# Start of a one-core vision tower: order of the first loads, scaling of the projection weights in halves, place of the bias-row products, and products that fill TensorE's wait

## The chip, the cores and the metric

The kernel runs on one core of one Trainium2 chip. The metric is the device time of one execution in microseconds (us); the median of several executions is given.

## The reference, cut to what matters

Patches of 64 images are normalised, projected and normalised again, then go through one attention layer and one layer of eight experts. The change lies in the first of these stages:

```
z = _layernorm(patches, ln1_g, ln1_b)                 # 64 x 36 patches of 768 values
z = jnp.einsum('bnp,pe->bne', z, W_proj) + b_proj     # W_proj 768 x 256
z = _layernorm(z, ln2_g, ln2_b)
z = jnp.concatenate([cls, z], axis=1) + pos_emb       # 37 tokens of 256 per image
```

The kernel never forms the first normalised z. It scales the rows of W_proj by ln1_g and takes from each column its mean, so that a product of the raw patches with these weights is already free of the patch mean; the product is later multiplied by the patch's reciprocal deviation, and a row c_row = ln1_b @ W_proj + b_proj is added.

## The kernel before, in words

Five engines run programs of their own, written out in order: TensorE (`pe`), VectorE (`v`), ScalarE (`act`), GpSimd (`pool`) and SyncE (`sp`). They meet at semaphores. Loads and stores are issued on two queues, SyncE's and ScalarE's, each from within its engine's program, so that a load stands behind whatever its engine waits for.

**The start.** SyncE issues colb (all column constants: biases, ln1_g, ln1_b), the first half of W_proj, rowb, tiles_sb (rows of the second normalisation, position and class rows) and const (identity matrix and tables). ScalarE issues the second half of W_proj (the same semaphore, wproj_loaded), xT and x_in of pair 0. TensorE waits for both halves and colb, and makes six products of ln1_b with W_proj in bank 7 (L1364). ScalarE scales W_proj by ln1_g in six steps (L753, w_scaled); it then issues xT and x_in of pairs 1 and 2. TensorE adds the scaled weights over their rows by six products with a matrix of ones (L1369, bank 6). VectorE takes the mean from w_scaled in two halves (L998, w_ready), makes add_rows (L1002) and c_row (L1004), and starts its pipeline.

**Phase 1** then goes over 11 pairs of groups (111 token rows each) in a software pipeline, `phase1(s)`. TensorE: twelve products (L1380), after which come transposes of an earlier pair (L1390). VectorE: x_shift from the sum column of pair s (L975), the reciprocal deviations, z_sb, t_sb, resid of earlier pairs. ScalarE: `round_part(s - 2)`, loads of pair s + 3, squares of pair s (L740). In the same steps `round_part(q)` rounds an expert weight part (raw_part, 512 KB) to a high half (L699), GpSimd makes the low half in place (L577), SyncE stores both (weight_hi L404, weight_lo L406) and loads the next part (L398) when the store of the part four earlier has landed. Nine parts are so treated in phase 1; on ScalarE's program the squares and the loads of x stand behind the rounding, and so behind the part's arrival. After phase 1 come the products of latents and rotated queries and keys, attention, the choice of experts and the expert layer, all in orders that the change leaves alone.

The mean is taken from the weights by:

```
v.scalar_tensor_tensor(w_scaled[:, k:k + 3, 0:DIM], bank[6][:, 0:DIM].unsqueeze(1).broadcast_to([128, 3, DIM]), -1.0 / PATCH_DIM,
                       w_scaled[:, k:k + 3, 0:DIM], ALU.mult, ALU.add).then_inc(S["w_ready"], 1)
```

Of the kernel before, what the change touches and what calls it, by code (L numbers as in the profile page):

```python
# [22 lines left out]
ROWS = PER_GROUP * TOKENS  # L23
# [62 lines left out]
def build(nc, patch_rows, patch_cols, consts, w_proj, rows_pack, row_tiles, wd, wq, wk, wv_o, cols_pack, rope, w_router,  # L86
# [7 lines left out]
    with whole:  # L94
# [142 lines left out]
        def lb(name, shape, dt=f32):  # L237
# [21 lines left out]
            "const_loaded colb_loaded wproj_loaded rows_loaded tiles_loaded weights_loaded part_hi part_lo "  # L259
# [124 lines left out]
        def _(sp):  # L384
            sp.dma_start(colb[:, :], cols_pack).then_inc(S["colb_loaded"], 16)
            sp.dma_start(wproj_sb[:, 0:3, :], w_proj[0:384, :].rearrange("(k p) n -> p k n", p=128)).then_inc(S["wproj_loaded"], 16)
# [29 lines left out]
            load_part(1)  # L416
            sp.dma_start(wd_sb[:, :, :], wd.rearrange("(k p) n -> p k n", p=128)).then_inc(S["late_loaded"], 16)
# [273 lines left out]
        def _(act):  # L691
# [9 lines left out]
            def load_rows(p):  # L701
                act.dma_start(x_in[:, p % X_AHEAD, :, :], patch_rows[p * LOAD_ROWS:(p + 1) * LOAD_ROWS, :]).then_inc(S[f"x_loaded{p % X_AHEAD}"], 16)
# [43 lines left out]
            act.dma_start(wproj_sb[:, 3:6, :], w_proj[384:768, :].rearrange("(k p) n -> p k n", p=128)).then_inc(S["wproj_loaded"], 16)  # L746
# [183 lines left out]
        def _(v):  # L930
# [64 lines left out]
            v.wait_ge(S["w_scaled_c"], 1)  # L995
# [4 lines left out]
            v.wait_ge(S["tiles_loaded"], 16)  # L1000
            v.wait_ge(S["rows_loaded"], 16)
            v.tensor_tensor(add_rows[:, :], tiles_sb[0:ROWS, 1, :], tiles_sb[0:ROWS, 2, :], ALU.add).then_inc(S["rows_ready"], 1)  # L1002
            v.wait_ge(S["c_ps"], 1)
            v.tensor_tensor(c_row[:, :], bank[7][0:ROWS, 0:DIM], b_proj[:, :], ALU.add).then_inc(S["rows_ready"], 1)  # L1004
            v.wait_ge(S["rows_ready"], 2)
# [30 lines left out]
            for s in range(PAIRS + 1):  # L1036
                phase1(s)
                if s == 5:
                    bias_and_router()
# [319 lines left out]
        def _(pe):  # L1359
            mm, tr = pe.matmul, pe.transpose  # L1360
            pe.wait_ge(S["wproj_loaded"], 32)
            pe.wait_ge(S["colb_loaded"], 16)
            for k in range(6):
                ins = mm(bank[7][0:ROWS, 0:DIM], colb[:, 16 + k:17 + k].broadcast_to([128, ROWS]), wproj_sb[:, k, :], start=(k == 0), stop=(k == 5))  # L1364
            ins.then_inc(S["c_ps"], 1)
            pe.wait_ge(S["ones_set"], 2)
            pe.wait_ge(S["w_scaled_c"], 1)
            for k in range(6):
                ins = mm(bank[6][:, 0:DIM], ones_sb[:, :], w_scaled[:, k, 0:DIM], start=(k == 0), stop=(k == 5))  # L1369
            ins.then_inc(S["sums_ps"], 1)  # L1370

# [29 lines left out]
            for s in range(PAIRS):  # L1401
                tokens_in(s)
                if s == 3:
# [336 lines left out]
```

## Time and profile before

| | |
|---|---|
| median of 3 executions | 820.51 us (818.3 to 823.32) |
| the profiled execution | 823.2 us, its span 821.4 us |
| busy TensorE / VectorE / ScalarE / GpSimd | 91% / 69% / 55% / 49% of the span |
| DMA | 153.55 MB, mean 187 GB/s |
| mean granted TensorE clock | 0.958 |

The span goes from the first to the last instruction; the profiled execution's time is 1.8 us longer. In the table "busy" is an average over stages with different limits.

### The profile page before, as it was taken

The page shows a single profiled execution, that of the slowest core. Times are in us where ns is not written, and L with a number is a line of the kernel's source. Part 1 is how long each engine was busy: PE and PEld are TensorE (multiplying, and loading weights), DVE is VectorE, ACT ScalarE, POOL GpSimd, SP SyncE. Part 2 cuts the span into 40 slices and gives each one's busy share as a digit, 9 for nine tenths or more (in the row PEclk, how much of TensorE's full clock was granted, in tenths as well). Part 3 has the DMA queues.
Part 4 walks back from the last instruction along what each step waited for, and adds up shares of the span by engine and source line. Part 5 has one row for each costly group of instructions (what it writes and reads, how often), then busy time and mean ns, then how long its engine had stood idle before and what let it go on. Part 6 is the DMA issues. An engine that isn't in the chain of part 4 may idle for free.

```text
span 821.4 us, 17099 instructions
## 1 busy us (share of the span) xinstructions
PE 748.7 (91%) x4304; PEld 625.1 (76%) x4305; DVE 564.2 (69%) x1566; ACT 454.6 (55%) x934; POOL 403.9 (49%) x440
## 2 busy tenths in 40 slices
PE   4998789879999999899999999997999999999981
PEld 3776545469898888468888888886888888888871
DVE  1685796447788887887676766774667677667762
ACT  1454733337687775455566655564555566656540
POOL 5132346567667663013445545552555455555533
PEclk9998989978999999989999999999999999999995
DMA  9999925877787777555859317547211124741111
GB/s 305 304 357 382 328 97 169 287 247 287 240 261 251 258 230 260 176 198 226 322 161 360 72 28 251 179 146 265 45 26 27 26 33 171 274 139 28 27 22 13
DMA packets 51069, 153.55 MB, mean 187 GB/s; under 512 B 9700, under 2 KB 25188, under 8 KB 44596
## 3 DMA queue, kind: packets, MB, share of 16 engines
q1 hardware_dynamic: 39156, 125.54, 42.5%
q0 software_dynamic: 8448, 11.72, 8.1%
q10 hardware_dynamic: 3392, 15.47, 5.4%
q8 instruction: 27, 0.44, 0.2%
q14 instruction: 46, 0.38, 0.1%
HBM read 98.99 MB, written 48.71 MB: 180 GB/s over the span
## 4 chain that ended last, share of the span: by engine, by line
PE 67%; DMA 12%; DVE 11%; issue 4%; SPq 3%; ACT 2%; POOL 1%; ACTq 0%; DVEq 0%; POOLq 0%
PE banks L1598 9%; PE banks L1600 8%; PE banks L1599 8%; PE banks L1616 5%; PE banks L1617 5%; PE banks L1618 5%; PE banks L1607 4%; DMA weight_lo<-raw_part 4%; PE banks L1463 3%; PE banks L1492 3%; PE banks L1502 3%; DMA raw_part<-expert_weights 3%; DMA up_sb<-weight_hi 2%; PE banks L1380 2%; DMA up_sb<-expert_rows 2%
## 5 line engine op out<-in xcount | busy, mean ns | idle before, releaser
L889 ACT ACTIVATE hid<-banks 128x512 f32<-128x512 f32 x88 | 52.6, 598 | 171.2 <-PE banks L1600 171.1
L1598 PE MATMUL banks<-up_sb,xsT_hi 128*128 x352 | 142.2, 404 | 5.7 <-issue 3.4
L1600 PE MATMUL banks<-up_sb,xsT_lo 128*128 x352 | 137.7, 391 | 0.0
L1599 PE MATMUL banks<-up_sb,xsT_hi 128*128 x352 | 137.6, 391 | 0.0
L577 POOL TENSOR_TENSOR raw_part<-raw_part,hi_part 128x512 fp32r<-128x512 f32 x72 | 90.0, 1270 | 71.0 <-DVE resid L965 37.0
L1276 DVE SCALAR_TENSOR_TENSOR hid<-gate_sb,hid 128x512 f32<-128x512 f32 x88 | 75.3, 855 | 68.9 <-ACT gate_sb L890 67.5
L1616 PE MATMUL banks<-down_sb,hidT_hi 128*128 x352 | 104.2, 296 | 2.7 <-ACT banks L884 2.6
L1617 PE MATMUL banks<-down_sb,hidT_hi 128*128 x352 | 100.5, 286 | 0.0
L1618 PE MATMUL banks<-down_sb,hidT_lo 128*128 x352 | 100.5, 285 | 0.0
L667 POOL TENSOR_TENSOR y_norm<-y_norm,down_sb 128x256 f32<-128x256 f32 x44 | 32.9, 748 | 117.0 <-DVE y_norm L1320 117.0
L675 POOL DMA_INDIRECT out<-y_out,x_token x44 | 70.4, 1599 | 36.7 <-POOL y_out L672 33.9
L1598 PEld LDWEIGHTS banks<-up_sb,xsT_hi 128*128 128x128 f32 x352 | 66.3, 188 | 18.3 <-issue 7.3
L1600 PEld LDWEIGHTS banks<-up_sb,xsT_lo 128*128 128x128 f32 x352 | 66.1, 188 | 14.3
L1599 PEld LDWEIGHTS banks<-up_sb,xsT_hi 128*128 128x128 f32 x352 | 66.4, 189 | 10.7
L1380 PE MATMUL banks<-w_scaled,xT 128*111 128x257 f32 x264 | 62.3, 394 | 11.1 <-DVE z_sb L970 9.9
L1616 PEld LDWEIGHTS banks<-down_sb,hidT_hi 128*128 128x128 f32 x352 | 68.4, 194 | 3.3 <-issue 3.1
L1617 PEld LDWEIGHTS banks<-down_sb,hidT_hi 128*128 128x128 f32 x352 | 68.4, 194 | 0.0
L1618 PEld LDWEIGHTS banks<-down_sb,hidT_lo 128*128 128x128 f32 x352 | 68.2, 194 | 0.0
L1380 PEld LDWEIGHTS banks<-w_scaled,xT 128*111 128x111 f32 x264 | 47.3, 182 | 24.3 <-issue 13.0
L1281 DVE SCALAR_TENSOR_TENSOR hidT_lo<-banks,hidT_hi 128x512 fp32r<-128x512 f32 x88 | 60.0, 682 | 1.7 <-ACT hidT_hi L895 1.6
L654 POOL DMA_INDIRECT xs<-x_rows,x_token x40 | 43.4, 1085 | 30.7 <-POOL x_token L652 26.9
L877 ACT ACTIVATE banks<-up_sb 128x512 f32 x88 | 55.4, 629 | 4.5 <-issue 4.5
(219 smaller groups left out, 1711.1 us busy)
## 6 DMA issues: line engine op xcount, KB each, us to landing
raw_part<-expert_weights SPq DMA_DIRECT2D x36, 512.0 KB, 6.1
weight_hi<-hi_part SPq DMA_DIRECT2D x36, 512.0 KB, 5.1
weight_lo<-raw_part SPq DMA_DIRECT2D x36, 512.0 KB, 4.1
up_sb<-weight_hi SPq DMA_DIRECT2D x12, 1024.0 KB, 7.2
up_sb<-weight_lo SPq DMA_DIRECT2D x12, 1024.0 KB, 10.1
up_sb<-expert_rows SPq DMA_DIRECT2D x8, 1024.0 KB, 14.2
x_in<-patch_rows ACTq DMA_DIRECT2D x11, 672.0 KB, 10.3
xT<-patch_cols ACTq DMA_DIRECT2D x11, 666.0 KB, 9.2
```

Of the source, the lines that this page charges most:

```text
L577: ins = pool.tensor_tensor(part.bitcast(f32r), part, hi_part[:, q % HI_BUFFERS, i * 512:(i + 1) * 512].bitcast(f32), ALU.subtract)
L675: pool.indirect_dma_start(out=out, out_offset=bass.IndirectOffsetOnAxis(ap=x_token[:, buf, :], axis=0), in_=y_out[:, par, :], in_offset=No ...
L877: A(bank[2 * c][:, :], up_sb[:, ds(at + U_BIAS_UP, 512)].bitcast(f32), ACT.Copy)
L1276: v.scalar_tensor_tensor(hid[:, c, :], gate_sb[:, c, :], 1.0, hid[:, c, :], ALU.add, ALU.mult).then_inc(S["hid_ready"], 1)
L1281: v.scalar_tensor_tensor(hidT[1][:, par, 4 * c:4 * c + 4, :], bank[4 + c][:, :].rearrange("p (k n) -> p k n", k=4), 0.5, hidT[0][:, par, 4 ...
L1380: ins = mm(bank[2 * par + i][0:ROWS, 0:ZCOLS], xT[:, s % X_AHEAD, i, k, :], w_scaled[:, k, :], start=(k == 0), stop=(k == 5))
L1598: mm(dst, xsT[0][:, par, k, :], up_weight(e, t, 0, at, 512), start=False, stop=True, skip_group_check=True)
L1599: mm(dst, xsT[0][:, par, k, :], up_weight(e, t, 1, at, 512), start=False, stop=True, skip_group_check=True)
L1600: ins = mm(dst, xsT[1][:, par, k, :], up_weight(e, t, 0, at, 512), start=False, stop=True, skip_group_check=True)
L1616: mm(y_bank, hidT[0][:, par, k, :], down_weight(e, 0, k * DIM, DIM), start=False, stop=True, skip_group_check=True)
L1617: mm(y_bank, hidT[0][:, par, k, :], down_weight(e, 1, k * DIM, DIM), start=False, stop=True, skip_group_check=True)
L1618: ins = mm(y_bank, hidT[1][:, par, k, :], down_weight(e, 0, k * DIM, DIM), start=False, stop=True, skip_group_check=True)
```

## The change

SyncE's first transfer is now its half of W_proj; colb comes second. Before it issues rowb and tiles_sb, SyncE waits until both halves have landed. const moves behind the second weight part. The halves have semaphores of their own (wproj_loaded, wproj_more). ScalarE scales its own half first (k = 3, 4, 5), then SyncE's, each step with a count of its own on w_scaled_c, and issues x_in of pair 0 behind the scalings and no longer ahead. TensorE makes 14 products of the matrix of ones with itself into bank 5, which nobody reads, then each product of the sums as soon as its weights are scaled; the six products of the bias row follow the twelve products of pair 0. VectorE makes add_rows and c_row behind phase1(0).

```
             sp.dma_start(wproj_sb[:, 0:3, :], ...).then_inc(S["wproj_loaded"], 16)      # was second
             sp.dma_start(colb[:, :], cols_pack).then_inc(S["colb_loaded"], 16)
+            sp.wait_ge(S["wproj_loaded"], 16)
+            sp.wait_ge(S["wproj_more"], 16)
             sp.dma_start(rowb[:, :], ...)
             sp.dma_start(tiles_sb[:, :, :], row_tiles)
-            sp.dma_start(const[:, :], consts).then_inc(S["const_loaded"], 16)
...
             load_part(1)
+            sp.dma_start(const[:, :], consts).then_inc(S["const_loaded"], 16)
...
             load_cols(0)
-            load_rows(0)
             act.wait_ge(S["colb_loaded"], 16)
             A(table_end[0:1, 0:1], colb[0:1, 0:1], ACT.Sqrt, scale=0.0)
-            act.wait_ge(S["wproj_loaded"], 32)
-            for k in range(6):
-                ins = A(w_scaled[:, k, 0:DIM], wproj_sb[:, k, :], ACT.Copy, scale=colb[:, 10 + k:11 + k])
-            ins.then_inc(S["w_scaled_c"], 1)
+            act.wait_ge(S["wproj_more"], 16)
+            for k in (3, 4, 5):
+                A(w_scaled[:, k, 0:DIM], wproj_sb[:, k, :], ACT.Copy, scale=colb[:, 10 + k:11 + k]).then_inc(S["w_scaled_c"], 1)
+            act.wait_ge(S["wproj_loaded"], 16)
+            for k in (0, 1, 2):
+                A(w_scaled[:, k, 0:DIM], wproj_sb[:, k, :], ACT.Copy, scale=colb[:, 10 + k:11 + k]).then_inc(S["w_scaled_c"], 1)
+            load_rows(0)
...
+            pe.wait_ge(S["ones_set"], 1)
+            for _ in range(14):
+                mm(bank[5][:, 0:128], ones_sb[:, :], ones_sb[:, :], start=True, stop=True)
             pe.wait_ge(S["ones_set"], 2)
+            for i, k in enumerate((3, 4, 5, 0, 1, 2)):
+                pe.wait_ge(S["w_scaled_c"], i + 1)
+                ins = mm(bank[6][:, 0:DIM], ones_sb[:, :], w_scaled[:, k, 0:DIM], start=(i == 0), stop=(i == 5))
             ins.then_inc(S["sums_ps"], 1)
...
                 tokens_in(s)
+                if s == 0:
+                    rows_of_bias()      # the six products that were L1364
```

SyncE's queue at the start of the program, before:

```order
L385 DMA colb<-cols_pack 128x24
L386 DMA wproj_sb<-w_proj 128x3x256
L387 DMA rowb<-rows_pack 128x512
L388 DMA tiles_sb<-row_tiles 128x768
L389 DMA const<-consts 128x1353
L398 DMA raw_part<-expert_weights 128x1024 [waits w_ready]
L414 DMA wvo_sb<-wv_o 128x3x256
```

and now:

```order
L385 DMA wproj_sb<-w_proj 128x3x256
L386 DMA colb<-cols_pack 128x24
L389 DMA rowb<-rows_pack 128x512 [waits wproj_more,wproj_loaded]
L390 DMA tiles_sb<-row_tiles 128x768
L399 DMA raw_part<-expert_weights 128x1024 [waits w_ready]
L415 DMA wvo_sb<-wv_o 128x3x256
L416 DMA wr_sb<-w_router 128x2x8
L399 DMA raw_part<-expert_weights 128x1024
L418 DMA const<-consts 128x1353
```

The half of W_proj stands first, rowb and tiles_sb behind a wait, const behind two weight parts.

TensorE from its first product to the second pair, before:

```order
L1364 MATMUL banks<-wproj_sb,colb 111x256 [waits colb_loaded,wproj_loaded]
L1364 MATMUL banks<-wproj_sb,colb 111x256 x5
L1369 MATMUL banks<-w_scaled,ones_sb 128x256 [waits w_scaled_c,ones_set]
L1369 MATMUL banks<-w_scaled,ones_sb 128x256 x5
L1380 MATMUL banks<-w_scaled,xT 111x257 [waits w_ready,xT_loaded0]
```

and now:

```order
L1370 MATMUL banks<-ones_sb 128x128 [waits ones_set]
L1370 MATMUL banks<-ones_sb 128x128 x13
L1374 MATMUL banks<-w_scaled,ones_sb 128x256 [waits w_scaled_c,ones_set]
L1374 MATMUL banks<-w_scaled,ones_sb 128x256 [waits w_scaled_c] x5
L1391 MATMUL banks<-w_scaled,xT 111x257 [waits w_ready,xT_loaded0]
L1391 MATMUL banks<-w_scaled,xT 111x257 x2
L1391 MATMUL banks<-w_scaled,xT 111x257 [waits w_ready]
L1391 MATMUL banks<-w_scaled,xT 111x257 x8
L1380 MATMUL banks<-wproj_sb,colb 111x256 [waits colb_loaded]
L1380 MATMUL banks<-wproj_sb,colb 111x256 x5
L1391 MATMUL banks<-w_scaled,xT 111x257 [waits xT_loaded1]
```

The six products with colb moved from in front of the sums to between pair 0 and pair 1; 14 products without a load to wait for stand first.

ScalarE at the start, before:

```order
L746 DMA wproj_sb<-w_proj 128x3x256
L705 DMA xT<-patch_cols 128x1332
L702 DMA x_in<-patch_rows 112x1536
L750 ACT_TABLE_LOAD
L750 ACTIVATE table_end<-colb 1x1 [waits colb_loaded]
L753 ACTIVATE w_scaled<-wproj_sb,colb 128x256 [waits wproj_loaded]
L753 ACTIVATE w_scaled<-wproj_sb,colb 128x256 x5
L705 DMA xT<-patch_cols 128x1332
```

and now:

```order
L748 DMA wproj_sb<-w_proj 128x3x256
L707 DMA xT<-patch_cols 128x1332
L751 ACT_TABLE_LOAD
L751 ACTIVATE table_end<-colb 1x1 [waits colb_loaded]
L754 ACTIVATE w_scaled<-wproj_sb,colb 128x256 [waits wproj_more]
L754 ACTIVATE w_scaled<-wproj_sb,colb 128x256 x2
L757 ACTIVATE w_scaled<-wproj_sb,colb 128x256 [waits wproj_loaded]
L757 ACTIVATE w_scaled<-wproj_sb,colb 128x256 x2
L704 DMA x_in<-patch_rows 112x1536
L707 DMA xT<-patch_cols 128x1332
```

The load of x_in of pair 0 moved behind three waits and the scalings.

## Rows read from the trace of the kernel before

**Rows 1.** The page: busy time of TensorE; DMA in 40 slices of the span.
```profile
PE 748.7 (91%) x4304; PEld 625.1 (76%) x4305; DVE 564.2 (69%) x1566; ACT 454.6 (55%) x934; POOL 403.9 (49%) x440
...
DMA  9999925877787777555859317547211124741111
```
**Rows 2.** Chain that ended last, 0 to 40 us: start us, us, what.
```profile
1.25 8.49 DMA wproj_sb<-w_proj
...
9.79 5.46 PE banks L1364 x12
15.25 2.82 PE banks L1369 x12
...
18.20 0.97 DVE w_scaled L998
...
19.31 10.67 PE banks L1380 x48
...
37.98 12.05 DMA weight_lo<-raw_part
```
**Rows 3.** The same chain, 30 to 125 us.
```profile
50.92 17.19 DMA weight_lo<-raw_part
68.13 12.77 DMA raw_part<-expert_weights
```
**Rows 4.** Windows: stretch, length, busy of each engine, granted clock, DMA share, GB/s.
```profile
2.50:20.00 17.50, 8.96 (x27) 6.79 (x28) 1.80 (x3) 3.83 (x8) 9.50 (x1) 1.00 1.03 351
20.00:30.00 10.00, 10.00 (x47) 7.79 (x45) 4.03 (x21) 2.36 (x6) 0.00 (x0) 1.00 0.90 280
30.00:81.00 51.00, 44.72 (x202) 35.23 (x203) 37.22 (x158) 27.62 (x56) 15.02 (x12) 0.93 1.03 360
...
103.00:110.00 7.00, 6.09 (x18) 3.03 (x16) 6.83 (x18) 1.19 (x3) 1.76 (x2) 1.00 0.00 0
```
**Rows 5.** Waits, 40 to 95 us: who waited for whom, us in total, times, longest.
```profile
ACT hi_part L699 <- DMA raw_part<-expert_weights: 15.5, 5, 4.7
```
**Rows 6.** DMA, 0 to 20 us: GB/s in 40 slices; issues, KB, us to landing.
```profile
GB/s 0 0 0 33 27 203 389 386 430 411 407 416 403 254 256 270 279 266 264 275 289 383 411 433 422 407 437 384 426 356 319 319 275 320 384 394 447 369 283 332
...
wproj_sb<-w_proj ACTq DMA_DIRECT2D x1, 384.0 KB, 3.5
wproj_sb<-w_proj SPq DMA_DIRECT2D x1, 384.0 KB, 8.5
...
colb<-cols_pack SPq DMA_DIRECT2D x1, 12.0 KB, 2.4
```
**Rows 7.** The page's DMA issues over the whole span.
```profile
raw_part<-expert_weights SPq DMA_DIRECT2D x36, 512.0 KB, 6.1
weight_hi<-hi_part SPq DMA_DIRECT2D x36, 512.0 KB, 5.1
weight_lo<-raw_part SPq DMA_DIRECT2D x36, 512.0 KB, 4.1
...
x_in<-patch_rows ACTq DMA_DIRECT2D x11, 672.0 KB, 10.3
xT<-patch_cols ACTq DMA_DIRECT2D x11, 666.0 KB, 9.2
```
**Rows 8.** Timeline of TensorE: start us, us, line, out<-in, count.
```profile
15.04 3.01 PE L1369 MATMUL banks<-w_scaled,ones_sb 128*128 128x256 f32 x12
...
42.70 5.45 PE L1380 MATMUL banks<-w_scaled,xT 128*111 128x257 f32 x24
...
89.09 5.44 PE L1380 MATMUL banks<-w_scaled,xT 128*111 128x257 f32 x24 [3.60 <-DVE z_sb L970]
```
**Rows 9.** Timeline, 0 to 45 us: TensorE's weight loads, ScalarE's queue and scalings.
```profile
9.79 0.35 ACTq L705 DMA_DIRECT2D xT<-patch_cols  x1
9.79 4.71 PEld L1364 LDWEIGHTS banks<-wproj_sb,colb 128*111 128x111 f32 x12 [9.46 <-DMA wproj_sb<-w_proj]
...
11.38 0.90 ACT L753 ACTIVATE w_scaled<-wproj_sb,colb 128x256 f32<-128x256 f32 x2
```

More of the change, by code:

```diff
@@ L258, in build @@
         S = {n: sem(n) for n in (
-            "const_loaded colb_loaded wproj_loaded rows_loaded tiles_loaded weights_loaded part_hi part_lo "
+            "const_loaded colb_loaded wproj_loaded wproj_more rows_loaded tiles_loaded weights_loaded part_hi part_lo "
             "zeroed mv_set ones_set "
@@ L384, in _ @@
         def _(sp):
+            sp.dma_start(wproj_sb[:, 0:3, :], w_proj[0:384, :].rearrange("(k p) n -> p k n", p=128)).then_inc(S["wproj_loaded"], 16)
             sp.dma_start(colb[:, :], cols_pack).then_inc(S["colb_loaded"], 16)
[L386 removed]
+            sp.wait_ge(S["wproj_loaded"], 16)
+            sp.wait_ge(S["wproj_more"], 16)
             sp.dma_start(rowb[:, :], rows_pack[0:2 * DIM].partition_broadcast(128)).then_inc(S["rows_loaded"], 16)
             sp.dma_start(tiles_sb[:, :, :], row_tiles).then_inc(S["tiles_loaded"], 16)
[L389 removed]
             def part_of(dram, q):
@@ L994, in _ @@
             v.wait_ge(S["ones_set"], 2)
-            v.wait_ge(S["w_scaled_c"], 1)
+            v.wait_ge(S["w_scaled_c"], 6)
             v.wait_ge(S["sums_ps"], 1)
@@ L999, in _, with rows_of_sums @@
                                        w_scaled[:, k:k + 3, 0:DIM], ALU.mult, ALU.add).then_inc(S["w_ready"], 1)
[L1000 to L1005, printed above, removed]
+            def rows_of_sums():
+                v.wait_ge(S["tiles_loaded"], 16)
+                v.wait_ge(S["rows_loaded"], 16)
+                v.tensor_tensor(add_rows[:, :], tiles_sb[0:ROWS, 1, :], tiles_sb[0:ROWS, 2, :], ALU.add).then_inc(S["rows_ready"], 1)
+                v.wait_ge(S["c_ps"], 1)
+                v.tensor_tensor(c_row[:, :], bank[7][0:ROWS, 0:DIM], b_proj[:, :], ALU.add).then_inc(S["rows_ready"], 1)
+                v.wait_ge(S["rows_ready"], 2)
             def bias_and_router():
@@ L1037, in _ @@
                 phase1(s)
+                if s == 0:
+                    rows_of_sums()
                 if s == 5:
@@ L1360, in _, with rows_of_bias @@
             mm, tr = pe.matmul, pe.transpose
[L1361 to L1365, printed above, removed]
+            pe.wait_ge(S["ones_set"], 1)
+            for _ in range(14):
+                mm(bank[5][:, 0:128], ones_sb[:, :], ones_sb[:, :], start=True, stop=True)
             pe.wait_ge(S["ones_set"], 2)
-            pe.wait_ge(S["w_scaled_c"], 1)
-            for k in range(6):
-                ins = mm(bank[6][:, 0:DIM], ones_sb[:, :], w_scaled[:, k, 0:DIM], start=(k == 0), stop=(k == 5))
+            for i, k in enumerate((3, 4, 5, 0, 1, 2)):
+                pe.wait_ge(S["w_scaled_c"], i + 1)
+                ins = mm(bank[6][:, 0:DIM], ones_sb[:, :], w_scaled[:, k, 0:DIM], start=(i == 0), stop=(i == 5))
             ins.then_inc(S["sums_ps"], 1)
+            def rows_of_bias():
+                pe.wait_ge(S["colb_loaded"], 16)
+                for k in range(6):
+                    ins = mm(bank[7][0:ROWS, 0:DIM], colb[:, 16 + k:17 + k].broadcast_to([128, ROWS]), wproj_sb[:, k, :], start=(k == 0), stop=(k == 5))
+                ins.then_inc(S["c_ps"], 1)
             def tokens_in(s):
@@ L1402, in _ @@
                 tokens_in(s)
+                if s == 0:
+                    rows_of_bias()
                 if s == 3:
```

2 lines of the change are left out of this document (1 added, 1 removed).

## The prediction

> **What bounds the kernel now.** I read the page first, then the chain that ended last, then the load of the DMA engines in stretches. TensorE is busy 91% of the span [rows 1], but the first eighth is another matter: there the DMA slices stand at 9, and only later do they fall. The chain begins with SyncE's half of the projection weights, which lands at 9.7 us, goes through twelve passes of the bias row (5.46 us), twelve of the sums (2.82), VectorE's first half of the mean (0.97) and reaches the first token product at 19.31 us [rows 2]. These are the steps that the change shortens. The same chain then leaves the compute engines at 37.98 us for a store of 12.05 us, and goes on through a store of 17.19 us and the load of a weight part of 12.77 us, which lands at 80.9 us [rows 2, 3]. ScalarE waited for such parts 15.5 us in five waits, with its squares and loads of x behind them [rows 5]. So phase 1 has two clocks: the compute pipeline, and the DMA engines.
>
> The DMA engines are full. Their share is 1.03 from 2.5 to 20 us and from 30 to 81 us; only 20 to 30 us shows 0.90 [rows 4]. I take 1.03 for full. One pair needs 672 + 666 KB of x and three times 512 KB of a part [rows 7], 2874 KB or 2.94 MB. At the 360 GB/s of 30 to 81 us [rows 4] that is 8.2 us. Pairs 4 to 10 started at 42.70 and 89.09 us [rows 8]: 46.4 us for six, 7.7 us each, while the twelve products take 5.45 us. The pipeline is slower than its products by about what the transfers ask. From 103 to 110 us the share is 0.00 [rows 4]: phase 1's transfers have run out, and everything behind depends on when the engines get there. A shift at 103 us should go to the end unchanged, since no order or amount of work behind it is touched.
>
> **The start, part by part.** *Landing of the weights.* ScalarE's half, first in its queue, landed 3.5 us after its issue, at 4.3 us; SyncE's, behind colb and issued at 1.25 us, took 8.5 us [rows 6]. The slices of half a microsecond add up to 0.73 MB at 4.5 us and 0.94 MB at 5.0 us [rows 6]; the two halves are 0.79 MB. Both first in their queues land between 4.3 and 5.5 us; I take 5.
>
> *colb.* It landed in 2.4 us, at 3.2 us [rows 6]. Now it stands behind 384 KB while xT stands behind the other half. It can't land before about 4 us; at the latest it lands when both halves, xT and colb (1.48 MB) have moved, which the slices reach at 6.5 us; with 0.5 us as my estimate for what follows the last byte, 7. ScalarE's first activation needs it, and all scalings. I take the late end, 6.6, since SyncE's half of before crept beside the larger rows of x in the same way.
>
> The Trainium skill, page "DMA: Bandwidth & Descriptors", section "Queues, rings and completion order", says that each DMA engine goes round its queues packet by packet, so colb's small packets would each wait for one of xT's; by strict order of issue colb would land near 4.5 us. The trace's 8.5 us against 3.5 us for equal halves fits the former, and the sum below comes out alike, because the sums wait for the filling products by then.
>
> *Scaling.* Six steps took from 9.77 to 12.28 us [rows 9], 0.42 us each: now 6.7 to 9.2 us. *Filling products.* Twelve passes of 256 columns took 5.25 us when TensorE had stood idle before, 0.44 us each, and 0.25 us each right after, at L1369 [rows 2, 8]; the granted clock's row says 1.00 for both [rows 4], yet the two paces are as 1.2 GHz to 2.4 GHz. A fp32 product is two passes here; 14 products of 128 columns are 28 passes of 0.22 us at the slow pace, 6.2 us, from 1.1 to 7.3 us. Bounds: 3.5 us at the fast pace, and 11 us if each pass costs its weight load instead (4.71 us for twelve, 0.39 us each [rows 9]). I take 7.3, by the row of the same shape of operands.
>
> *Sums.* Six products at the fast pace are 3.0 us [rows 8]: 7.3 to 10.4 us. The last scaling at 9.2 us plus one product gives 9.7, so the products decide. Then 0.15, 0.97 and 0.14 us as before [rows 2]: first token product at 11.7 us in place of 19.31, **7.6 us earlier**. Without the filling the sums would run at 0.88 us each and end at 12.
>
> *Bias row.* The six products now follow pair 0 at the fast pace, 12 x 0.24 = 2.9 us, and stand ahead of pair 1. Pair 1 ends at 11.7 + 5.35 + 2.9 + 5.35 = 25.3 us in place of 30.0 us. The **compute pipeline gains 4.7 us**: 7.6 less 2.9. VectorE's c_row waits for these products at about 20 us; behind that wait stands only phase1(1), whose other condition, the squares of pair 0, comes at about the same time, since x_shift follows pair 0 at about 17.2 us. No charge.
>
> *New waits of SyncE.* Behind the two waits stand rowb and tiles_sb, wanted at about 17 us and issued at 5; no charge. const, moved behind two parts, is wanted behind pair 3, at about 37 us; it is issued at about 14 us. No charge there, but its 0.69 MB now stand ahead of the third weight part.
>
> **What the DMA engines make of it.** All that must move before the part that lands at 80.9 us is the same set as before: all x, the weights, the parts and stores ahead of it. const is in it either way. What changes is the time in which the engines had less to do. Before: 10 us at 0.90 in place of 1.03, that is 1.3 us. That hole came because the weight parts waited for w_ready (20 us) when the first loads had run out; now they are asked for at 12.5 us, when 4 MB of x, rowb and tiles_sb still queue. So it closes: -1.3 us. New holes: xT, colb and the halves have moved at 6.4 us; rowb is issued at 5.0, and the first issues, at 0.8 us (colb's landing at 3.2 less its 2.4), needed until 2.5 us before bytes flowed in number [rows 6], 1.7 us: data from 6.7 us. A hole of 0.3 us. x_in of pair 0 is issued when ScalarE has seen its waits, at about 6.8, data from 8.5; rowb and tiles_sb, 0.65 MB, last until 8.4. 0.1 us. Sum: -1.3 + 0.4 = **-0.9 us**. If bytes and not the busy share are what counts, 280 against 360 GB/s over 10 us [rows 4] leave 0.8 MB, 2.2 us: -1.8 us. The remaining 3.8 us of the compute gain become longer waits for the weight parts: 15.5 us before, about 19 now. Behind the part at 80.9 us come 22 us of pipeline that don't change.
>
> The same page, section "Where 436 GB/s comes from", gives about 358 GB/s as what HBM grants a core; the 360 GB/s over 51 us agree with it, and by that rule the -1.8 us would hold. Its "Issuing engines are not separate DMA queues" says that two queues save only issue time, which speaks against this change beyond its first microseconds.
>
> The profiled execution (823.2 us, span 821.4) would become 822.3; against the median of 820.51, which is 2.7 lower, I forecast **819.6 us**, and 818.0 to 820.5 for this case.
>
> **Rivals.** *A: the gain passes.* The part loads, stores and x all shift by the compute gain because packets are served faster where both queues always have work, or because the stalls come from the order of the stores and not from the load. For it: TensorE was busy all of 20 to 30 us [rows 4], and in short slices the engines moved 430 GB/s and more [rows 6]. Against: share 1.03 over 51 us. Its time: 820.5 - 4.7 = 815.8; up to -6.7 (813.8) if the filling products end before the scalings. Chance 0.25.
>
> *B: slower.* ScalarE's issues stand behind its scalings. If they are held until these have run (9.2 us), and not merely given to the engine, x_in and the four loads behind it bring data from 10.9 us, while rowb and tiles_sb end at 8.4: a hole of 2.5 us in place of 0.1, and the sum is -1.3 + 0.3 + 2.5 = +1.5 us: 822.0. It decides from a hole of 1 us on. Against: before, the issue of xT came at 9.79 us, before the scalings ended at 12.28 [rows 9]. If in addition x, running 4.7 us ahead, takes shares from the parts in SyncE's queue, with const before the third, another 1 to 2 us: 823.5. Chance 0.2.
>
> *C: the start doesn't come early.* colb at 7 and filling products at the pace of weight loads (to 12.1 us) put the sums at 15.1 and the first token product at 16.3; compute gains 0.1 us, and the DMA hole of 20 to 30 us closes by half: 820 us. Chance 0.1.
>
> The forecast keeps 0.45. The rows of A's far end and of B's give the range 814.5 to 823.0. One per cent, 8.2 us, is about what a measurement of this kernel can tell from no change; even the whole 7.6 us at the first token product is less. Only an unforeseen shift, such as other stretches at the half clock in later phases (the mean is 0.93 in 30 to 81 us [rows 4]), gets there: faster 0.05, same 0.91, slower 0.04.
>
> **What would show it.** In the new profile: both halves landed by 5.5 us; filling products until 7 to 8 us; first token product between 11 and 13 us; the bias row's passes at 0.25 us behind pair 0; DMA share near 1.03 in 20 to 30 us; ScalarE's waits for raw_part near 19 us; the last products of pair 10 (89.09 us before) about 1 us earlier, and everything behind by the same amount. The forecast is wrong if pair 10 starts at 84 to 85 us (A), or later than 90 us with a hole between 8 and 11 us (B). It would also be wrong if the share is well under 1 between 30 and 60 us, for then the transfers had room which I deny them.

## The result: slower by 1.1 to 1.4%, and the rows of the changed kernel

The changed kernel took 827.55 us (median of 4 executions, 824.81 to 830.79), the kernel before 819.4 us (median of 4, 809.65 to 823.32). The ratio of their times is 1.0143, with a 95% interval of [1.0097, 1.0190]; timed once more on another occasion it was 1.0112 [1.0043, 1.0181]. All ratios in this text leave out executions over 1.5% above the fastest of the same kernel, so that they differ a little from the quotient of the medians, which is 1.0099 here and 1.0089 the second time. The forecast was 819.6 us, at most 823. The profiled execution took 828.65 us, its span 826.9 us against 821.4.

TensorE's start went as foretold, and a little better. The timeline of TensorE in the changed kernel (start us, us, line, what, count; in brackets the idle time before and its releaser):

```profile
1.12 5.59 PE L1370 MATMUL banks<-ones_sb 128*128 128x128 f32 x28 [1.12 <-DVE w_scaled L936]
6.54 2.76 PE L1374 MATMUL banks<-w_scaled,ones_sb 128*128 128x256 f32 x12
10.55 5.44 PE L1391 MATMUL banks<-w_scaled,xT 128*111 128x257 f32 x24 [1.25 <-DVE w_scaled L1002]
15.82 2.75 PE L1380 MATMUL banks<-wproj_sb,colb 128*111 128x256 f32 x12
...
46.30 7.33 PE L1391 MATMUL banks<-w_scaled,xT 128*111 128x257 f32 x24 [7.99 <-DMA const<-consts]
...
91.76 5.44 PE L1391 MATMUL banks<-w_scaled,xT 128*111 128x257 f32 x24 [0.51 <-DVE z_sb L974]
98.72 2.91 PE L1432 MATMUL banks<-work,wd_sb 128*128 128x407 f32 x8
```

The first token product is at 10.55 us instead of 19.31 [rows 2], 8.8 us earlier (7.9 us earlier than the mean of four profiles of the kernel before, 17.8 to 19.3). Pair 4 begins at 46.30 us instead of 42.70 and pair 10 at 91.76 instead of 89.09 [rows 8]. So between 16 and 46 us the pipeline loses 12.4 us, 8.0 of them in one wait for const. The last row is the first product with wd, behind phase 1's pipeline. I call its start **the end of phase 1**: 98.72 us here and 98.9 us in the second profile of the changed kernel, 95.1, 94.9, 91.8 and 90.4 us (mean 93.05) in four profiles of the kernel before. Of the 9 to 12 us that the executions take longer by the ratios, 5.8 us are there by then. In the means of the same profiles the first product of the expert layer is 7.1 us late, its last product 7.4 us and the end of the span 8.2 us.

The issues of SyncE, in the timeline of its queue (us, length of the issue itself):

```profile
5.58 0.33 SPq L389 DMA_DIRECT2D rowb<-rows_pack  x1
...
13.23 0.44 SPq L418 DMA_DIRECT2D const<-consts  x1
...
14.19 6.47 SPq L420 DMA_DIRECT2D wq_sb<-wq  x1
20.70 3.02 SPq L421 DMA_DIRECT2D wk_sb<-wk  x1
23.77 7.81 SPq L422 DMA_DIRECT2D router_row<-rows_pack  x1
31.62 4.89 SPq L423 DMA_DIRECT2D rope_sb<-rope  x1
36.56 10.16 SPq L399 DMA_DIRECT2D raw_part<-expert_weights  x1
46.76 2.73 SPq L405 DMA_DIRECT2D weight_hi<-hi_part  x1
```

A first issue takes 0.3 to 0.5 us. From 14.19 us on SyncE stands in its issues, 35 us in six of them. The load of the third weight part is issued in full at 46.7 us; it has landed ten microseconds later, when ScalarE rounds it. The chain of work that ended last, 0 to 130 us, runs through these held issues (L420 to L423, 22 us) and this load; TensorE's wait for const isn't on it:

```profile
14.19 6.47 SPq L420
20.70 3.02 SPq L421
23.77 7.81 SPq L422
31.62 4.89 SPq L423
36.56 20.08 DMA raw_part<-expert_weights
```

ScalarE's timeline at that part, and its waits (0 to 110 us: who for whom, us, times, longest):

```profile
56.66 1.06 ACT L701 ACTIVATE hi_part<-raw_part 128x1024 fp32r<-128x1024 f32 x1 [11.58 <-DMA raw_part<-expert_weights]
...
ACT hi_part L701 <- DMA raw_part<-expert_weights: 21.3, 3, 11.6
```

In the kernel before the same ten issues stand between 20.05 and 25.74 us, none longer than 0.8 us:

```profile
22.42 0.51 SPq L418 DMA_DIRECT2D wq_sb<-wq  x1
22.97 0.50 SPq L419 DMA_DIRECT2D wk_sb<-wk  x1
23.51 0.64 SPq L420 DMA_DIRECT2D router_row<-rows_pack  x1
24.20 0.78 SPq L421 DMA_DIRECT2D rope_sb<-rope  x1
25.02 0.72 SPq L398 DMA_DIRECT2D raw_part<-expert_weights  x1
```

and its ScalarE rounds the third part at once:

```profile
44.59 1.04 ACT L699 ACTIVATE hi_part<-raw_part 128x1024 fp32r<-128x1024 f32 x1
```

What the DMA engines moved, in windows of the changed kernel (stretch, length, busy of TensorE, its weight loads, VectorE, ScalarE, GpSimd, granted clock, DMA share, GB/s):

```profile
0.00:50.00 50.00, 37.52 (x165) 30.17 (x167) 21.69 (x86) 15.60 (x34) 16.40 (x11) 0.90 0.98 272
...
6.00:12.00 6.00, 4.75 (x26) 3.86 (x25) 2.56 (x3) 2.29 (x6) 6.00 (x1) 1.00 0.92 200
12.00:20.00 8.00, 8.00 (x39) 6.46 (x38) 2.57 (x14) 2.36 (x6) 0.00 (x1) 1.00 1.03 304
20.00:30.00 10.00, 9.21 (x42) 6.87 (x40) 5.92 (x24) 3.10 (x6) 0.72 (x1) 1.00 1.04 282
30.00:50.00 20.00, 10.68 (x42) 8.09 (x42) 10.43 (x44) 6.24 (x13) 4.26 (x4) 0.75 1.04 291
50.00:81.00 31.00, 25.19 (x111) 19.75 (x110) 17.38 (x75) 17.64 (x34) 9.53 (x8) 0.89 1.02 374
```

and of the kernel before:

```profile
0.00:50.00 50.00, 38.14 (x164) 29.95 (x166) 22.59 (x95) 19.29 (x41) 18.93 (x13) 1.00 0.96 311
...
6.00:12.00 6.00, 2.21 (x5) 1.69 (x6) 0.00 (x0) 2.23 (x6) 6.00 (x1) 1.00 1.04 315
12.00:20.00 8.00, 6.75 (x23) 5.10 (x22) 1.80 (x3) 0.28 (x1) 0.00 (x1) 1.00 1.03 367
30.00:50.00 20.00, 19.18 (x92) 15.36 (x93) 16.54 (x71) 12.92 (x26) 7.51 (x6) 1.00 1.03 328
50.00:81.00 31.00, 25.54 (x112) 19.86 (x111) 20.68 (x87) 14.70 (x32) 7.51 (x6) 0.89 1.02 380
```

From 12 to 50 us the share is 1.03 to 1.04, and under it the changed kernel moves 304, 282 and 291 GB/s. The kernel before moved 367 GB/s in the first of these windows and 328 in the last; in the middle one, 20 to 30 us, this profile of it moved 280 at a share of 0.90 [rows 4], its three other profiles 325 to 361. From 50 us on both move alike. Over 50 us the four profiles of before moved 311, 321, 325 and 331 GB/s (mean 322), the changed kernel 272. 50 us times the 50 GB/s between them is 2.5 MB, and at the 374 GB/s of the stretch behind that is 6.7 us, about what phase 1 lost (an estimate). In 30 to 50 us TensorE is busy 10.68 us instead of 19.18. In its wait for const, 38.3 to 46.3 us, the granted clock fell: its mean there is 0.60, then 0.50 (the lower of its two levels, 1.2 GHz) to 50 us, and pair 4's products took 7.33 us instead of 5.45; from 50 to 60 us it is 0.99.

The DMA view of 0 to 20 us (GB/s in 40 slices) has the hole between 6.5 and 9.0 us (64 to 156), and its list of issues (KB, us from issue to landing; of the first 60 us) shows what is slow:

```profile
GB/s 0 0 0 25 125 236 301 385 379 455 343 437 267 64 74 90 119 156 266 373 252 258 285 203 293 289 415 407 431 317 262 233 229 266 301 265 272 265 280 337
...
const<-consts SPq DMA_DIRECT2D x1, 676.5 KB, 33.0
...
wproj_sb<-w_proj SPq DMA_DIRECT2D x1, 384.0 KB, 4.3
wproj_sb<-w_proj ACTq DMA_DIRECT2D x1, 384.0 KB, 4.7
...
wvo_sb<-wv_o SPq DMA_DIRECT2D x1, 384.0 KB, 19.6
...
wd_sb<-wd SPq DMA_DIRECT2D x1, 256.0 KB, 32.8
```

### The profile page after: what moved, and what is told of

Same layout as the page of the kernel before. It is cut to its first block, busy times and chain, and to the rows that moved or that the text cites. A ratio compares the mean times of both kernels' runs of the same rounds, so it can differ in the third digit from the quotient of the medians.

```text
span 826.9 us, 17156 instructions
## 1 busy us (share of the span) xinstructions
PE 752.4 (91%) x4332; PEld 629.4 (76%) x4333; DVE 565.5 (68%) x1566; ACT 454.7 (55%) x934; POOL 404.7 (49%) x440
## 4 chain that ended last, share of the span: by engine, by line
PE 60%; DMA 13%; DVE 10%; SPq 7%; issue 5%; POOL 2%; ACT 2%; ACTq 0%; POOLq 0%; DVEq 0%
PE banks L1611 9%; PE banks L1613 8%; PE banks L1612 8%; DMA raw_part<-expert_weights 5%; PE banks L1629 5%; PE banks L1630 4%; PE banks L1631 4%; PE banks L1620 4%; PE banks L1476 2%; DMA up_sb<-weight_hi 2%; DMA x_rows<-x 2%; PE banks L1505 2%; PE banks L1515 2%; SPq L439 2%; DMA up_sb<-expert_rows 2%
## 5 line engine op out<-in xcount | busy, mean ns | idle before, releaser
L1391 PE MATMUL banks<-w_scaled,xT 128*111 128x257 f32 x264 | 64.5, 403 | 17.3 <-DMA const<-consts 8.0
L1620 PE MATMUL banks<-const,hid 128*128 128x128 f32 x352 | 53.3, 274 | 5.4 <-DVE hid L1283 5.4
```

The lines of the kernel that those rows point to most:

```text
L1391: ins = mm(bank[2 * par + i][0:ROWS, 0:ZCOLS], xT[:, s % X_AHEAD, i, k, :], w_scaled[:, k, :], start=(k == 0), stop=(k == 5))
L1620: ins = tr(bank[4 + c][:, k * 128:(k + 1) * 128], hid[:, c, k * 128:(k + 1) * 128], ident)
```

## The experiments

Ratios are to the kernel before, timed alongside on the same chip, with a 95% interval. Timed together were 1 to 4, 5 to 8, 9 to 12, 15 and 16, and 17 and 18; ratios of different groups are compared only by way of the kernel before. The profile's numbers are of one execution each. "Held" is said of an issue of SyncE that takes more than 1 us.

**1. const fifth again.** The changed kernel with one line back in its place:

```
 sp.dma_start(tiles_sb[:, :, :], row_tiles)
+sp.dma_start(const[:, :], consts)      # and not behind load_part(1)
```

> The changed kernel, with the load of const back in its old place behind tiles_sb. Theory X (crowding: SyncE's loads are asked for at 11 us, beside ScalarE's loads of x, both get slow, SyncE can't place its issues, and the third weight part lands at 56.7 us): const still has to move, now further ahead; TensorE's wait of 8.0 us for const goes, but the third part lands at 50 us or later and pair 10 starts less than 2 us earlier than the 91.8 us of the changed kernel. Theory Y (const itself: TensorE stands 8 us for the identity matrix and everything follows): pair 10 starts at about 84 us, and the kernel is at the time before or up to 4 us under it.

1.0047 [1.0013, 1.0081], 820.1 us. TensorE's wait for const is gone, phase 1 ends at 96.5 us. But 0.5% is left, the third part is still rounded only at 52.34 us, and pair 10 begins at 90.43 us, as the first theory had it and not the second.

**2. Parts asked for later.** SyncE waits for the first pair's products before the first part:

```
 sp.wait_ge(S["w_ready"], ...)
+sp.wait_ge(S["z_ps"], 1)
```

> The changed kernel, with SyncE waiting for the products of pair 0 (about 16 us) before it issues the first weight part and all behind it. Theory X: x of pairs 1 and 2 then moves alone, near 400 GB/s; SyncE's issues of wq to rope take under 1 us each again, the third part lands at about 45 us or earlier, and the kernel gains 4 us or more on the changed one. Theory Y: const comes 5 us later still, TensorE waits for it as long or longer, and the kernel is as slow as the changed one or slower. Theory Z (the DMA engines' total sets the end): 4 us less of work for them at the start cost up to 4 us.

1.0081 [1.0043, 1.0119], 823.49 us. Phase 1 ends at 96.4 us, the wait for const is 2.31 us, and issues are still held (wq 7.05 us, router_row 7.93). Neither theory fits alone: the wait for const got shorter and the issues stayed held. Later by one pair isn't late enough to part the two queues.

**3. The small loads behind the parts.** wd, wq, wk, router_row and rope, about 1 MB (2.9 us of issues in the kernel before) and all unused in phase 1, go from ahead of the third part to behind part 3:

```
-sp.dma_start(wd_sb ...); (wq_sb ...); (wk_sb ...); (router_row ...); (rope_sb ...)
 ...
+if q == 3:  # the same five
```

> The changed kernel, with the loads of wd, wq, wk, router_row and rope behind the fourth weight part's stores instead of ahead of the third part. Theory X: what blocks SyncE is this row of small packets in its queue ahead of the third part; without it the third part lands before 40 us, and the kernel is 6 us or more faster than the changed one, so under the one before. Theory Y: const stands where it stood, 2 parts and wvo ahead of it, TensorE's wait stays near 8 us and no more than 2 us are won. Theory Z: the same bytes before the end of phase 1, at most 2 us.

1.0070 [1.0036, 1.0104], 823.13 us. Up to 60 us no issue of SyncE took over 0.6 us; behind the loads' new place, at 72 to 80 us, three took 1.28, 2.62 and 3.73 us. So the holding comes with the row of loads and moves with it. Yet const still lands late (TensorE waits 7.81 us), the third part is rounded at 49.96 us and phase 1 ends at 98.6 us: with no issue held in the first 60 us a loss of 0.7% remains, and the 6 us that the first theory promised didn't come.

**4. No filling products.**

```
-for _ in range(14):
-    mm(bank[5][:, 0:128], ones_sb[:, :], ones_sb[:, :], start=True, stop=True)
```

> The changed kernel without the 14 filling products. All theories: the sums run at the slow pace, end some 2.5 us later (12 in place of 9.3 us) and the first token product starts at about 13 us. Under X and Z this is hidden behind the transfers: the time stays within 2 us of the changed kernel, and may fall a little because SyncE's loads are asked for later. If the first products set the end, it would be 2 to 5 us slower.

1.0071 [1.0040, 1.0103], 822.52 us. TensorE's timeline of this kernel, its sums and first token product:

```profile
6.24 5.46 PE L1371 MATMUL banks<-w_scaled,ones_sb 128*128 128x256 f32 x12 [6.24 <-ACT w_scaled L754]
...
12.94 5.44 PE L1388 MATMUL banks<-w_scaled,xT 128*111 128x257 f32 x24 [1.25 <-DVE w_scaled L1002]
```

Without the filling, the sums' twelve passes take 5.46 us instead of 2.76, as 1.2 GHz to 2.4, and the first token product comes 2.4 us later. That costs the kernel nothing that can be measured: the changed kernel, not timed alongside here, stood at 1.0143 [1.0097, 1.0190] and 1.0112 [1.0043, 1.0181], if anything above. An earlier start is worth nothing here.

**5. The changed kernel again**, beside 6 to 8, without an edit.

> The changed kernel once more, on the chip of the next three. All theories: 1.0 to 1.9% slower than the one before (ratio 1.0143 with 1.0097 to 1.019 before), SyncE's issues of wq to the third part held up for 25 to 35 us in sum, TensorE's wait for const 6 to 9 us.

1.0112 [1.0043, 1.0181], 825.22 us; end of phase 1 at 98.9 us, const waited for 8.03 us. The loss repeats, and in its size.

**6. The loads of before under the compute of after.** No wait of SyncE before rowb, const fifth, x_in of pair 0 ahead of the wait for colb; filling, halves and bias row as changed:

```
-sp.wait_ge(S["wproj_loaded"], 16); sp.wait_ge(S["wproj_more"], 16)
 ...
+sp.dma_start(const[:, :], consts)      # fifth
 ...
 load_cols(0)
+load_rows(0)                           # and not behind the scalings
```

> The changed kernel with the order of the loads almost as before: SyncE doesn't wait before rowb, const stands fifth, and ScalarE issues x_in of pair 0 ahead of the scalings. What is left of the change is W_proj ahead of colb, the halves, the filling products and the bias row behind pair 0. Theory X (crowding): the first token product at 10.5 to 13 us, and SyncE's loads still asked for at 11 us beside x, so its issues are still held up and the kernel is 0.3 to 0.8% slower than the one before. Theory H (the hole between 6 and 10 us is the loss, where the changed kernel moved 0.8 MB less): all of the loss goes, and the kernel is within 0.2% of the one before or faster.

1.0009 [0.9970, 1.0049], 816.48 us, end of phase 1 at 92.6 us. The whole loss is gone and nothing is gained, with the first token product at 10.45 us. Windows of this kernel:

```profile
6.00:12.00 6.00, 4.75 (x25) 3.85 (x24) 2.66 (x3) 2.22 (x6) 6.00 (x1) 1.00 1.00 344
...
0.00:50.00 50.00, 42.21 (x192) 34.43 (x194) 23.28 (x95) 15.60 (x34) 16.42 (x11) 0.97 0.99 318
```

The 50 us are back at the bytes of before, though wq is held 3.78 us, router_row 7.70 us and the third part 8.79 us, and though the third part is rounded only at 50.98 us. The changed kernel, timed alongside (5), was 1% slower than this. The loss is in the loads' order, not in the compute part of the change, and held issues (some 30 us of them here) don't make it by themselves.

**7, 8 and 11. 6 with the parts later, and with the small loads late too.** 7 is 6 with SyncE waiting for two pairs' products (`sp.wait_ge(S["z_ps"], 2)`) before the first part; 8 is 7 with the five loads of experiment 3 behind part 3; 11 is 8 once more, with more executions.

> The one before this, with SyncE also waiting for the products of pair 1 (about 22 us) before the first weight part and all behind it, so that they are asked for as late as before the change (20 us). Theory X: no issue is held up over 1 us, the third part lands by 42 us, and the kernel is 3 us or more faster than the last and within 0.3% of the one before. Theory H: the same time as the last, or slower by the part loads' delay.

> As the last, with wd, wq, wk, router_row and rope loaded behind the fourth part's stores. Theory X: the row of small packets no longer stands between the first parts and the stores; phase 1 ends 2 to 4 us earlier than in the kernel before, which it beats by 0.2 to 0.5%. Theory Z (the engines' total sets the end): within 1 us of the last one.

> The kernel with the old loads, SyncE held until the products of pair 1 and the later-used weights behind the fourth part's stores, in more rounds. If its profile is right (span 812.6), it is 0.2 to 0.6% faster than the one before; its former ratio was 1.0001 with 0.9957 to 1.0045, so the gain may be nothing.

7: 1.0037 [1.0000, 1.0075]. 8: 1.0001 [0.9957, 1.0045]. 11: 0.9997 [0.9971, 1.0023]. In 7 issues are still held (the third part 4.61 us) and the third part is rounded at 48.8 us, against the expectation. In 8 no issue is held up to 60 us (at 66 us, behind the small loads, one takes 5.86), the third part is rounded at 41.2 us, and from 30 to 50 us more is moved than in any profile of the kernel before (328 to 346 GB/s):

```profile
30.00:50.00 20.00, 17.99 (x87) 14.52 (x88) 15.71 (x67) 12.70 (x24) 7.51 (x6) 1.00 1.02 377
```

Phase 1 ends at 90.5 us (8) and 90.9 us (11), in the range of before (90.4 to 95.1), and the times agree with that: the gain that was expected of them didn't come.

**9, 13 and 14. The kernel before against itself**, to see what of its profile is chance.

> The kernel before, unchanged, for a second profile of it. All theories: the ratio to itself is 1.000, within its interval. The profile shown of before lies 4 us above the median of its executions; a second one should tell how much of the differences between single profiles behind 110 us (up to 6 us in the attention and expert stages) is chance.

> The kernel before once more, for its profile alone. The two so far reach the first product with wd (the end of phase 1 for TensorE) at 95.1 and 94.9 us, the two of the changed kernel at 98.7 and 98.9, yet variants that reach it at 90.5 to 92.6 us are timed no faster than before. If the kernel before often reaches it at 91 to 93 us, those equal times are explained, and the loss of the changed kernel in phase 1 is 6 us and not 3.8.

> As the last: a fourth profile of the kernel before. Between 90 and 96 us if phase 1 varies from execution to execution, 94.5 to 95.5 if not.

9: 1.0023 [0.9994, 1.0053], so that a kernel against itself came out at 0.2%. Ends of phase 1 at 94.9, 91.8 and 90.4 us. The window from 20 to 30 us, first in 9, then in 14:

```profile
20.00:30.00 10.00, 10.00 (x46) 7.81 (x46) 4.03 (x20) 2.76 (x7) 0.00 (x0) 1.00 1.00 325
```

```profile
20.00:30.00 10.00, 10.00 (x46) 7.80 (x45) 3.92 (x20) 3.24 (x8) 0.00 (x0) 1.00 1.04 361
```

The share was 1.00, 1.02 and 1.04 in these three and 0.90 in the profile that I predicted from: the hole which the forecast closed for its gain stood in one of four executions of this kernel.

**10. const late alone.** 6 with const behind the second part, so the changed kernel with x_in and SyncE's wait put back:

> The changed kernel without SyncE's wait before rowb and with x_in of pair 0 issued ahead of the scalings, but const left behind the second weight part. It differs by const's place alone from the kernel that came out at 1.0009. Theory C (const's place costs most: TensorE waits for the identity matrix behind pair 3, and 0.69 MB more stand ahead of the third part when the engines are slow): TensorE's wait for const 6 to 8 us again, 1.006 to 1.010 of the kernel before. Theory H (the hole at 6 to 12 us costs most): 1.000 to 1.004.

1.0039 [1.0006, 1.0071], 819.99 us. The 6 to 12 us window is full (352 GB/s), const lands early enough that no wait for it is long, and the third part is issued for 9.42 us and rounded at 51.33. Phase 1 ends at 93.5 us, in the range of the kernel before. A late const alone costs some 0.3 to 0.4%, which is hardly more than the 0.2% of the kernel before against itself in the same group (9).

**12. Padded rows.** 8 with the rows of patch_rows 6336 bytes apart and not 6144, to test whether the slowness of two loading queues is that of rows at an even distance:

```
-patch_rows[p * LOAD_ROWS:(p + 1) * LOAD_ROWS, :]
+patch_rows[p * LOAD_ROWS:(p + 1) * LOAD_ROWS, 0:2 * PATCH_DIM]   # array padded by 48 values a row
```

> As the last, but the rows of patch_rows in memory are 6336 bytes apart in place of 6144; the same bytes are loaded. Theory P (loads of x_in are slow, 280 to 310 GB/s while xT alone moves at 400, because rows at multiples of 1 KB from each other collide in memory): x_in lands 1 to 3 us earlier and the rate in 12 to 30 us rises over 350 GB/s. Otherwise (the rate is set by how many loads run at once) nothing changes by more than 3%.

1.0023 [0.9993, 1.0053]. 12 to 30 us, first of 12 and then of 11:

```profile
12.00:30.00 18.00, 17.24 (x80) 13.60 (x78) 8.36 (x37) 4.52 (x11) 0.01 (x1) 1.00 0.96 318
```

```profile
12.00:30.00 18.00, 17.16 (x80) 13.51 (x78) 8.44 (x38) 4.62 (x12) 0.01 (x1) 1.00 0.99 322
```

192 bytes more from row to row change nothing. Other distances weren't tried.

**15. x_in first.** The changed kernel, with x_in of pair 0 ahead of the wait for colb:

```
 load_cols(0)
+load_rows(0)                           # and not behind the scalings
```

> The changed kernel with x_in of pair 0 issued ahead of the scalings, as before; SyncE's wait and const's late place stay. Theory H1 (SyncE's wait makes the hole): the engines move under 250 GB/s in 6 to 12 us and the kernel stays at 1.008 to 1.014. Theory H2 (x_in's place makes the hole): 330 GB/s or more there, and 1.003 to 1.006, as with const late alone (1.0039).

1.0049 [1.0014, 1.0084], 819.92 us, end of phase 1 at 94.1 us. Window and TensorE's wait for const:

```profile
6.00:12.00 6.00, 4.58 (x22) 3.54 (x21) 2.72 (x3) 2.15 (x6) 6.00 (x1) 1.00 1.01 351
```

```profile
44.27 7.74 PE L1391 MATMUL banks<-w_scaled,xT 128*111 128x257 f32 x24 [6.27 <-DMA const<-consts]
```

The hole of 6 to 12 us is filled, 351 GB/s instead of 200, by that one line, as the second theory had it. The four other profiles with x_in behind the scalings, SyncE's wait and the changed compute part (1 to 3 and 5) have 263, 249, 212 and 211 GB/s there, so the depth of the hole varies, but none comes near 351.

**16. The loads' order alone.** The kernel before, with only the order and the waits of the loads as changed; scalings, sums and bias row in the old order, so that the first token product is at 14.28 us.

> The kernel before with the loads of the changed one alone: W_proj ahead of colb, SyncE's wait for both halves, const behind the second part, x_in of pair 0 behind the scalings. Bias row first, no halves, no filling products. Theory L (the order of loads is the loss, the compute part is worth a little or nothing): 1.007 or more. Theory E (the loss comes from asking early, which the compute part makes possible): the first token product at 16 us or later, SyncE's issues seldom held up, and 1.000 to 1.005.

1.0040 [1.0002, 1.0077], 820.35 us; end of phase 1 at 94.8 us, the wait for const 3.49 us, the window of 6 to 12 us at 263 GB/s. The time is the second theory's, but issues are held all the same (wq 5.63 us, the third part 9.58). So the order of the loads costs something without the early start too, but less than with it. With the first token product at 14.28, 12.94 (4) and 10.55 us the ratios are 1.0040, 1.0071 and 1.0112 to 1.0143: the earlier this order starts, the more it seems to lose, though the intervals overlap.

**17 and 18. The small loads late**, in 6 (17) and in the kernel before (18), without holding anything else.

> The changed kernel with the old order of the first loads (as the variant at 1.0009) and wd, wq, wk, router_row and rope loaded behind the fourth part's stores; SyncE isn't held. Theory X (the row of small packets behind the first parts is what holds SyncE's issues up): no issue is held up over 2 us, phase 1 ends at 88 to 91 us for TensorE (before: 90.4 to 95.1), and the time is 0.994 to 0.999 of the kernel before. If the engines' total load sets the end: 1.000 within 0.3%, as with SyncE held (0.9997).

> The kernel before with nothing changed but wd, wq, wk, router_row and rope loaded behind the fourth part's stores. It tells what the later place of 1 MB is worth without the early start. Theory X: SyncE isn't held up in the kernel before, so nothing is won, 0.998 to 1.002. If it is the 1 MB less ahead of the parts that counts: phase 1 ends 2 to 3 us earlier, 0.996 to 0.998.

17: 1.0014 [0.9987, 1.0042]; 18: 1.0015 [0.9987, 1.0043], its phase 1 ending at 92.3 us. 17 has no held issue up to 60 us and four of 1.8 to 2.2 us behind that, and of the profiles the earliest end of phase 1, 89.3 us, as expected; the faster time that was expected with it didn't come:

```profile
30.00:50.00 20.00, 16.92 (x74) 13.36 (x75) 14.25 (x63) 11.59 (x23) 6.69 (x6) 0.91 1.02 390
```

Its span is 811.1 us, but its median in the timing, 816.34, is no better than before's. Of all versions none beats the kernel before by more than its interval.

## Why the prediction was wrong, step by step

**What held.** Both halves landed 4.3 and 4.7 us after their issue, by 5.5 us (forecast 5). The filling products ran from 1.12 to 6.7 us (7.3), 0.20 us a pass for 0.22. colb landed at 5.6 us (6.6). The first token product came at 10.55 us (11.7), the bias row's passes at 0.23 us each, pair 1 ended at 23.8 us (25.3). ScalarE's waits for the parts came to 21.3 us (19), but in three waits of up to 11.6 us and not in longer ones of the five before, so the sum is right by luck. And the compute gain, 8.8 us at its start, is worth nothing: 6 against before shows it (first token product at 10.45 us, 1.0009). That phase 1's end follows the transfers is borne out by all 20 profiles: five that moved 270 to 282 GB/s in the first 50 us end it at 96.4 to 98.9 us, five with 293 to 312 at 93.5 to 97.3, ten with 315 to 341 at 89.3 to 94.9, while first token products at 10.3 to 10.8 us go with ends from 89.3 to 98.9. Bytes moved measure the pipeline's progress too, so this shows that the two go together, not which of them drives.

**"I take 1.03 for full"; "what changes is the time in which the engines had less to do".** This step failed first. A share of 1.03 is the share of time in which packets are under way, not a rate. A share of 1.02 to 1.04 goes with 282 to 304 GB/s in the changed kernel, with 328 to 367 in the one before and with 377 to 390 in 8 and 17. That the set of bytes up to a part is the same doesn't fix its time. The rows had said so: 351 and 360 GB/s at 1.03 [rows 4], 430 in slices, 254 to 280 in others [rows 6]. I took a mean of them as the law, and 360 GB/s for the engines' pace, which 8 and 17 passed over 20 us (377 and 390). The -1.3 us rested besides on the 0.90 of a single execution. The "4 MB" that were to queue at 12.5 us are wrong too: of the 5.6 MB of the halves, colb, rowb, tiles_sb and x of three pairs, 351 GB/s from 2.5 us on [rows 4] leave some 2 MB.

**"No charge" for SyncE's queue, and for const.** SyncE's loads are now asked for from 11.3 us on instead of 20, while ScalarE's x loads of three pairs are under way. Then the issues themselves wait, 3 to 10 us each, and what stands behind them, the third weight part, is rounded at 56.7 us in place of 44.6. const, issued at 13.23 us, took 33.0 us to land at 46.2; I had it wanted at 37 us and arriving in time, with no row on how long a load issued there takes. Here the 8.0 us wait arose, and the half clock in it and behind it. Experiment 6 shows that held issues without the late const and the hole cost nothing measurable, 3 that the late const and the hole without held issues still cost 0.7%, and 10 that the late const and held issues without the hole cost 0.4% (0.7% at the interval's end).

**The hole of 0.4 us.** Rival B looked at the right load, x_in, and had its mechanism wrong and its hole two microseconds too late. x_in was not held until the scalings had run, its issue came at 5.71 us. But slices at 64 to 156 GB/s stand between 6.5 and 9.0 us, and from 7 to 8 us ScalarE's queue moved no packet at all. The DMA view of 6 to 9 us (queue: packets, MB, share of the 16 engines) shows SyncE's queue, q1, with 95 packets of some 2 KB, which fits rowb, one row of 2 KB spread to 128 partitions, in nearly two thirds of the engines' time, beside ScalarE's, q10, with more bytes in less than a third of that time:

```profile
q1 hardware_dynamic: 95, 0.18, 63.9%
q10 hardware_dynamic: 52, 0.20, 19.0%
```

The 6 to 12 us window moved 200 GB/s for 315, 0.7 MB less or 2 us at 351 GB/s, five times the charge. Experiment 15, with SyncE's wait still in, shows that x_in's place makes it. The row alone doesn't: in 15, with x_in beside it, 78 packets of q1 took 19.9% of the engines' time in these 3 us, some 0.12 us each instead of 0.32. Why they are slower when ScalarE's queue has nothing is open.

**How the parts add up.** With x_in put back, 1.0049 is left; with const put back, 1.0047; with x_in and SyncE's wait put back, 1.0039; with all three, 1.0009. The changed kernel had 1.0112 and 1.0143. Taken singly from the level of 6 (1.0009), the late const adds 0.3% (10) and x_in behind the scalings with SyncE's wait 0.4% (1), which makes 1.0077, while the two together measured 1.0112 and 1.0143. So they cost more than the sum, which would fit bytes and not waits: with less moved in the first 12 us, all of SyncE's row comes later, const among it, and const then decides. That reading is argued from the windows; the intervals, 0.35% to 0.7% each way, are too wide to prove that the parts don't simply add. And phase 1 holds 5.8 of the 9 to 12 us only. Another 1.3 us are lost between it and the first product of the expert layer, 0.3 us within that layer and 0.8 us behind its last product, where no instruction was changed; two profiles against four don't tell whether that is chance.

**Range and chances.** The range didn't hold its own rivals: A's far end is 813.8 and B's 823.5 us, the range 814.5 to 823.0. And A's 6.7 us don't follow from what it names: filling products that end before the scalings save the 0.7 us from 10.4 to 9.7, which makes 5.4. The measured time lies above B's end as well, and a loss of over one per cent had a chance of 0.04. B's second clause, that x takes shares from SyncE's queue with const ahead of the third part, comes nearest to what happened, and put it at 1 to 2 us; no rival had SyncE's issues held or TensorE waiting for const.

**Left open.** What fills up when SyncE's issues are held: seven transfers of its queue or so stood ahead of the held ones. But in the kernel before seven stood ahead of the third part's load too, at 25.02 us, and its issue took 0.72 us, so that the number doesn't decide. Why kernels that load on both queues from 11 us on move 273 to 317 GB/s from 20 to 30 us, and loads with stores 369 to 395 from 50 to 81 us: 192 bytes more between rows aren't it (12), packet size and the sharing between queues weren't tried apart. And why 8, 11 and 17, with spans of 812.6, 815.2 and 811.1 us, aren't measured faster; most executions of the kernel before lie between 809.7 and 822.4 us, so that single profiles within 5 us of each other say little. Not tried either is x_in late with SyncE's wait gone, which would part these two.

## What to carry to other kernels

Where transfers set the end of a stage, as here, an earlier start of the compute engines can be worth nothing, and moving loads to get it is a risk: judge the order of loads by the bytes moved per window, not by the DMA share. A load that is moved back needs a row on how long loads issued at that moment take to land, and each issue behind it a row on how long issues take when the queue is crowded. And before a forecast is built on a hole in one trace, look for the hole in another execution.

## What the runs showed of the hardware

An issue on SyncE's queue took 0.3 to 0.5 us when little was under way and up to 10.2 us with some seven transfers of its queue ahead of it, but also 0.72 us with seven ahead (kernel before, 25.02 us). At DMA shares of 1.02 to 1.04 the rate ranged from 282 to 390 GB/s. A load of 256 KB (wd) took 32.8 us to land right behind one of 676.5 KB (const) that took 33.0 us, so that in a crowded queue the size says little. While mainly a row of 2 KB spread to 128 partitions was under way, the slices showed 64 to 156 GB/s, but with loads of x beside it the same 3 us moved 339 GB/s (15). Twelve fp32 passes of 256 columns took 5.46 us after idling and 2.76 us after the filling products, while the granted clock's row shows 1.00 for both.
